# A transformer layer on eight cores: the second attention shifted by one stage against the hidden products, and the first sub-tile's lo part moved up

## Chip, cores and metric

The kernel runs on the 8 cores of one Trainium2 chip. Each core takes 16 of 128 graphs of 64 nodes, so 1024 rows of 512 numbers, and no core waits for another. The metric is the device time of the slowest core in microseconds, the median of the runs shown.

## The reference

One pre-norm transformer layer, in float32, with attention masked by each graph's adjacency:

```python
nx = _layernorm(x, ln1_g, ln1_b)
q, k, v = nx @ Wq + bq, nx @ Wk + bk, nx @ Wv + bv          # 8 heads of 64
scores = jnp.einsum('bqhd,bkhd->bhqk', q, k) / np.sqrt(HEAD_DIM)
scores = jnp.where(adj_mask[:, None, :, :], scores, NEG)
attn = jax.nn.softmax(scores, axis=-1)
out = jnp.einsum('bhqk,bkhd->bqhd', attn, v).reshape(B, S, H) @ Wo + bo
x = x + out
nx = _layernorm(x, ln2_g, ln2_b)
mlp = jax.nn.gelu(nx @ W1 + b1, approximate=False) @ W2 + b2
return x + mlp
```

## The kernel before

**Tiles.** A core's 1024 rows are two tiles of 512, each of four sub-tiles of 128 rows (two graphs); sub-tiles 0 to 3 are the first tile, 4 to 7 the second. Layer norm runs a sub-tile at a time: VectorE takes the row statistics (`row_stats`), mean and variance (`mean_and_variance`), GpSimd raises the variance to −1/2 (`norm_power`, the rows' rstd), VectorE makes z (`normalise`), TensorE transposes z into the bank ps_zT (`turn`), ScalarE reads that out with gain and bias (`full_zT`). The number in a turn's or a norm's call counts through: 0 to 7 are the first layer norm, 8 to 11 the second one of the first tile, 12 to 15 that of the second tile.

**Products.** float32 products are made of three passes over float32r parts: each operand is cut into a hi part (ScalarE, `cut_hi`, `hi_zT`, `left_hi`, `hi_h`) and a lo part (GpSimd `cut_lo` and `left_lo`, VectorE `lo_zT`, `lo_o`, `cut_h`, `right_sum` and `right_lo` for the combined operands), and `three` (lines 1207 to 1211) issues hi·lo, hi·hi, lo·hi.

**Attention of a sub-tile.** TensorE: `scores` into ps_pair; VectorE: `apply_mask`, `shift` (row maximum and subtraction); ScalarE: `exps`; VectorE: `divide` (sum, reciprocal, product); TensorE: `transpose_probs` into ps_pT; ScalarE: `out_pT`; TensorE: `attend` into ps_o; ScalarE and VectorE: `out_o`, `lo_o`; TensorE: `project_out`; VectorE: `residual`, then the statistics of the second layer norm.

**The stretch that the change concerns** (105 to 152 us of the profile). The first tile's rows go through W1 with a product that is combined as in a Strassen scheme: eight hidden products, each of two halves (`hidden_half(q, 0)`, `(q, 1)`, six matmuls each; ScalarE saves the first half with `snapshot`, the sum with `stash`). They fill TensorE while the second tile's four sub-tiles go through attention. In turn t (1 to 3), before: transposes of sub-tile 4+t's probabilities, the turn of an earlier sub-tile, the scores of the next one, two first halves, attend of 4+t, two second halves, projection of 4+t. After the loop follow turn 14, `down(0)`, `down(1)` (W2 products, twelve matmuls each), turn 15, and `down(2)` to `down(6)`. `right_sum` prepares the second tile's combined operands, `sums(j)` and `left_lo(j)` (GpSimd) those of W1; they are first used by `p6(0)` behind `down(6)`.

**What sets the order.** Each engine's program is written out by hand, in a function of its own, and an engine runs it in order; semaphores tie them together. The two banks `ps_unit` alternate through the list `STREAM` (lines 48 to 55): a step that writes a bank waits until the step two places earlier in the list has been read out. GpSimd's program (lines 527 to 598) mixes norm_power, weight cuts and the sums, so an operation that waits holds up all behind it.

Of the kernel before, what the change touches and what calls it, by code (L numbers as in the profile page):

```python
# [51 lines left out]
for t in range(SL):  # L52
    STREAM += [("hidden", 2 * t), ("hidden", 2 * t + 1), ("project", SL + t)]
# [23 lines left out]
def build_program():  # L77
# [27 lines left out]
    with ctx:  # L105
# [360 lines left out]
        def _(pool):  # L466
# [101 lines left out]
            norm_power(SUBS + SL + 1)
# [1 line left out]
            norm_power(SUBS + SL + 2)  # L570
# [2 lines left out]
            norm_power(SUBS + SL + 3)
# [326 lines left out]
        def _(dve):  # L900
# [677 lines left out]
```

## Time and profile before

| | |
|---|---|
| time, median of 3 runs | 293.26 us (293.07 to 294.58) |
| the profiled execution | 293.43 us, of which the slowest core's span is 291.8 us |
| spans of the eight cores | 290.6 to 291.8 us |
| granted clock of TensorE | 1.000 to 0.998 of full speed on all cores |
| busy share of the span | TensorE 97%, VectorE 59%, GpSimd 53%, ScalarE 50% |

The profile is of core 1, the slowest. Its times count from the start of that core's span. A matmul's record is longer than its slot, since matmuls are pipelined; the distance from one start to the next is the slot.

### The profile page before, as it was taken

What the parts mean: (1) busy time and instruction counts of PE and PEld (TensorE: products, weight loads), DVE (VectorE), ACT (ScalarE), POOL (GpSimd) and SP (SyncE); (2) the same over time, 40 slices, a digit from 0 to 9 for tenths busy, and PEclk for the clock granted to TensorE, in tenths of its full rate; (3) what the DMA queues carried; (4) which work ended last, traced back from release to release, by engine and by line L of the source; (5) the groups of instructions that cost most, each with busy time, mean ns of one, the idle gap of its engine ahead of it and who ended that gap; (6) DMA issues with size and microseconds to landing.
All of it is one profiled execution on the core that took longest, in us unless ns stands there. A gap on an engine that the chain in (4) does not pass through costs nothing.

```text
span 291.8 us, 5355 instructions; the slowest of 8 cores (290.6 to 291.8 us)
## 1 busy us (share of the span) xinstructions
PE 283.3 (97%) x1741; PEld 229.8 (79%) x1741; DVE 171.5 (59%) x268; ACT 147.1 (50%) x280; POOL 155.9 (53%) x128
## 2 busy tenths in 40 slices
PE   6799999999999999999999999999999999999995
PEld 5588888887877877777877888888888888888884
DVE  3787611566574667768689646574856644323233
ACT  2776289242465656568977627415135443333230
POOL 1626934990044007949750895998979995000000
PEclk9999999999999999999999999999999999999999
DMA  5998200004004000260496003040645300000003
GB/s 153 305 284 255 71 0 3 0 2 146 2 1 147 0 2 0 70 180 7 130 252 196 0 0 110 3 145 0 144 147 144 146 0 0 2 1 0 0 0 144
DMA packets 16298, 23.29 MB, mean 80 GB/s; under 512 B 1416, under 2 KB 8720, under 8 KB 16272
## 3 DMA queue, kind: packets, MB, share of 16 engines
q1 hardware_dynamic: 16256, 22.96, 26.0%
q8 instruction: 14, 0.23, 0.3%
q14 instruction: 12, 0.10, 0.1%
q10 hardware_dynamic: 16, 0.00, 0.0%
HBM read 20.86 MB, written 2.10 MB: 79 GB/s over the span
## 4 chain that ended last, share of the span: by engine, by line
PE 89%; DMA 5%; POOL 2%; DVE 1%; SPq 1%; issue 1%; DVEq 0%; POOLq 0%
PE ps_unit L1209 14%; PE ps_unit L1211 13%; PE ps_unit L1210 13%; PE ps_o L1209 5%; PE ps_o L1211 5%; PE ps_o L1210 5%; PE ps_pair L1209 5%; PE ps_pair L1211 4%; PE ps_pair L1210 4%; PE ps_unit L1275 3%; PE ps_pT L1209 2%; PE ps_pT L1211 2%; PE ps_pT L1210 2%; DMA rows<-x 2%; DMA left_raw<-W 2%; PE ps_o L1333 1%
## 5 line engine op out<-in xcount | busy, mean ns | idle before, releaser
L501 POOL TENSOR_TENSOR left_raw<-left_raw,left_raw 128x512 f32<-128x512 f32 x24 | 34.2, 1432 | 15.3 <-DVE T_lo L1029 9.6
L482 POOL TENSOR_TENSOR w_lo<-w_raw,w_hi 128x512 fp32r<-128x512 f32 x24 | 33.1, 1401 | 17.1 <-ACT w_hi L607 17.1
L1008 DVE TENSOR_TENSOR h_lo<-h,h_hi 128x512 fp32r<-128x512 f32 x24 | 24.8, 1034 | 21.6 <-ACT h_hi L707 21.3
L524 POOL TENSOR_TENSOR left_part<-left_raw,left_part 128x512 fp32r<-128x512 f32 x20 | 27.5, 1401 | 6.5 <-ACT left_part L718 6.5
L707 ACT ACTIVATE h_hi<-h 128x512 fp32r<-128x512 f32 x23 | 14.5, 632 | 29.0 <-PE ps_o L1211 28.1
L476 POOL TENSOR_TENSOR rstd<-var_eps,neg_half 128x1 f32<-128x1 f32 x16 | 10.1, 636 | 34.5 <-DVE var_eps L914 32.7
L1209 PE MATMUL ps_o<-w_lo,h_hi 128*128 128x512 f32 x64 | 24.9, 389 | 0.0
L1211 PE MATMUL ps_o<-w_hi,h_lo 128*128 128x512 f32 x64 | 24.9, 389 | 0.0
L1210 PE MATMUL ps_o<-w_hi,h_hi 128*128 128x512 f32 x64 | 24.9, 389 | 0.0
L695 ACT ACTIVATE h<-h,cols_sb 128x512 f32<-128x512 f32 x16 | 11.5, 716 | 23.9 <-DVE h L1044 23.9
L718 ACT ACTIVATE left_part<-left_raw 128x512 fp32r<-128x512 f32 x20 | 11.6, 622 | 16.4 <-POOL left_raw L501 16.4
L1008 DVE TENSOR_TENSOR h_lo<-snap,h_hi 128x512 fp32r<-128x512 f32 x8 | 5.9, 742 | 17.0 <-ACT h_hi L707 17.0
L907 DVE BATCH_NORM_STATS2 stats<-rows 128x6 f32<-128x512 f32 x16 | 11.1, 691 | 6.2 <-DMA rows<-x 5.4
L1211 PEld LDWEIGHTS ps_o<-w_hi,h_lo 128*128 128x128 f32 x64 | 12.0, 188 | 2.5
L1210 PEld LDWEIGHTS ps_o<-w_hi,h_hi 128*128 128x128 f32 x64 | 12.0, 188 | 2.5
L1209 PEld LDWEIGHTS ps_o<-w_lo,h_hi 128*128 128x128 f32 x64 | 12.0, 188 | 2.5
L607 ACT ACTIVATE w_hi<-w_raw 128x512 fp32r<-128x512 f32 x24 | 13.8, 623 | 0.0
L623 ACT ACTIVATE yT_full<-ps_zT,cols_sb 128x128 f32<-128x128 f32 x32 | 12.0, 460 | 2.7 <-PE ps_zT L1290 2.6
L1209 PE MATMUL ps_unit<-zT_lo,wk_hi 128*128 128x512 f32 x32 | 13.1, 410 | 0.0
L1209 PE MATMUL ps_pair<-w_lo,h_hi 128*128 128x512 f32 x32 | 12.8, 399 | 0.2
L1209 PE MATMUL ps_unit<-zT_lo,wq_hi 128*128 128x512 f32 x32 | 12.8, 400 | 0.0
L1209 PE MATMUL ps_unit<-wo_lo,oT_hi 128*128 128x512 f32 x32 | 12.5, 392 | 0.0
(194 smaller groups left out, 811.2 us busy)
## 6 DMA issues: line engine op xcount, KB each, us to landing
left_raw<-W SPq DMA_DIRECT2D x28, 256.0 KB, 4.6
w_raw<-W SPq DMA_DIRECT2D x16, 256.0 KB, 6.5
rows<-x SPq DMA_DIRECT2D x8, 256.0 KB, 8.4
w_raw<-W SPq DMA_DIRECT2D x2, 1024.0 KB, 6.2
out<-rows SPq DMA_DIRECT2D x8, 256.0 KB, 2.2
wv_raw<-Wv SPq DMA_DIRECT2D x4, 256.0 KB, 6.6
wq_raw<-Wq SPq DMA_DIRECT2D x4, 256.0 KB, 8.1
wk_raw<-Wk SPq DMA_DIRECT2D x4, 256.0 KB, 8.8
```

The costliest lines, as they stand in the source:

```text
L482: pool.tensor_tensor(lo, raw, hi.bitcast(FP32), ALU.subtract).then_inc(w_ready_pool, 1)
L501: pool.tensor_tensor(out[:, :, :], a[:, :, :], b[:, :, :], sign).then_inc(left_sums, 1)
L524: pool.tensor_tensor(lo[:, :, :], raw[:, :, :], hi[:, :, :].bitcast(FP32), ALU.subtract)\
L607: act.activation(hi, raw, ACT.Copy).then_inc(w_hi_ready, 1)
L623: act.activation(full[:, c, :], turned(m)[:, c, :], ACT.Identity, bias=beta_col[:, c:c + 1], scale=g_col[:, c:c + 1]).then_inc(zT_full_rea ...
L695: ins = act.activation(h_rows(r), h_rows(r), ACT.Gelu, bias=b1_col[:, c:c + 1])
L707: act.activation(h_hi[:, r % 2, :], h_rows(r), ACT.Copy).then_inc(late_h_hi_ready, 1)
L718: act.activation(hi[:, :, :], raw[:, :, :], ACT.Copy).then_inc(left_hi_ready, 1)
L1008: dve.tensor_tensor(h_lo[:, q % 2, :], h_rows(q), h_hi[:, q % 2, :].bitcast(FP32), ALU.subtract)\
L1209: pe.matmul(ps, lhs_hi, rhs_lo, start=start, stop=False, skip_group_check=adds_on)
L1210: pe.matmul(ps, lhs_hi, rhs_hi, start=False, stop=False, skip_group_check=adds_on)
L1211: return pe.matmul(ps, lhs_lo, rhs_hi, start=False, stop=stop, skip_group_check=adds_on)
```

## The change

**The start.** VectorE makes the lo part of the first sub-tile (`lo_zT(0)`) right behind its full columns, ahead of the statistics of the third. ScalarE makes its two full columns ahead of the weight cuts V1 to V3. TensorE's first V product takes hi·hi and lo·hi for three chunks, then for the fourth, then hi·lo for all four, and the turn of sub-tile 1 comes one matmul earlier.

**The second attention.** Attend of sub-tile n moves to the head of the next turn, in front of the next sub-tile's transposes, and its projection behind that turn's second halves. The first halves of the next pair come behind the projection. Projections 4 to 6 now write ps_zT, the turns' bank, and wait until ScalarE has read the last turn out of it; projection 7 writes ps_unit[0] and stands between the two parts of down(0). The projections leave `STREAM`, so the hidden products alone alternate the ps_unit banks. VectorE's mask and shift come one sub-tile earlier against oT_lo and residual; the z of sub-tiles 4 and 5 comes right behind their variance, and right_sum(13) stands ahead of residual(7).

The place where GpSimd cuts, sums and raises variances, from the W1 sums on. An `rstd` row is a norm_power, `left_raw` rows are sums(0), `left_part` rows left_lo(0), `w_2_lo` the cut of W2's chunk 2. Before:

```order
L501 TENSOR_TENSOR left_raw_101<-left_raw_98,left_raw_99 128x512
L501 TENSOR_TENSOR left_raw_99<-left_raw_99,left_raw_100 128x512
L501 TENSOR_TENSOR left_raw_98<-left_raw_99,left_raw_98 128x512
L476 TENSOR_TENSOR rstd<-var_eps,neg_half 128x1
L524 TENSOR_TENSOR left_part_138<-left_raw_98,left_part_139 128x512
L524 TENSOR_TENSOR left_part_141<-left_raw_101,left_part_142 128x512
L524 TENSOR_TENSOR left_part_140<-left_raw_100,left_part_143 128x512
L476 TENSOR_TENSOR rstd<-var_eps,neg_half 128x1
L482 TENSOR_TENSOR w_2_lo<-w_2_raw,w_2_hi 128x512
L482 TENSOR_TENSOR w_3_lo<-w_3_raw,w_3_hi 128x512
L482 TENSOR_TENSOR w_4_lo<-w_4_raw,w_4_hi 128x512
L482 TENSOR_TENSOR w_5_lo<-w_5_raw,w_5_hi 128x512
```

After, from norm_power(13) on:

```order
L481 TENSOR_TENSOR rstd<-var_eps,neg_half 128x1
L506 TENSOR_TENSOR left_raw_101<-left_raw_98,left_raw_99 128x512
L506 TENSOR_TENSOR left_raw_99<-left_raw_99,left_raw_100 128x512
L506 TENSOR_TENSOR left_raw_98<-left_raw_99,left_raw_98 128x512
L481 TENSOR_TENSOR rstd<-var_eps,neg_half 128x1
L529 TENSOR_TENSOR left_part_138<-left_raw_98,left_part_139 128x512
L529 TENSOR_TENSOR left_part_141<-left_raw_101,left_part_142 128x512
L529 TENSOR_TENSOR left_part_140<-left_raw_100,left_part_143 128x512
L481 TENSOR_TENSOR rstd<-var_eps,neg_half 128x1
L487 TENSOR_TENSOR w_2_lo<-w_2_raw,w_2_hi 128x512
L487 TENSOR_TENSOR w_3_lo<-w_3_raw,w_3_hi 128x512
L487 TENSOR_TENSOR w_4_lo<-w_4_raw,w_4_hi 128x512
```

Each norm_power has moved up by one group of work: 13 ahead of the sums, 14 ahead of left_lo, 15 ahead of the cuts of W2's chunks 2 to 7.

VectorE behind the projection of sub-tile 7. `rows` is the residual, `z` a normalised sub-tile, `yT_full` and `t_raw` the four operations of a right_sum, `h_lo` a cut_h. Before, residual(7), its statistics, h_lo(1), z(15), h_lo(2), right_sum(13), h_lo(3):

```order
L996 TENSOR_TENSOR rows<-ps_unit,rows 128x512
L907 BN_STATS stats<-rows 128x6
L912 BN_AGGR moments<-stats 128x2
L914 TENSOR_SCALAR var_eps<-moments 128x1
L1008 TENSOR_TENSOR h_lo<-h,h_hi 128x512
L921 TENSOR_SCALAR z<-rows,moments,rstd 128x512
L1008 TENSOR_TENSOR h_lo<-h,h_hi 128x512
L1016 TENSOR_TENSOR yT_full<-yT_full 128x2x128
L1017 TENSOR_TENSOR yT_full<-yT_full 128x2x128
L1019 TENSOR_TENSOR t_raw<-yT_full 128x2x128
L1021 TENSOR_TENSOR yT_full<-yT_full,t_raw 128x2x128
L1008 TENSOR_TENSOR h_lo<-h,h_hi 128x512
```

After, z(14), right_sum(13), residual(7), its statistics, z(15), h_lo(2) and h_lo(3):

```order
L929 TENSOR_SCALAR z<-rows,moments,rstd 128x512
L1024 TENSOR_TENSOR yT_full<-yT_full 128x2x128
L1025 TENSOR_TENSOR yT_full<-yT_full 128x2x128
L1027 TENSOR_TENSOR t_raw<-yT_full 128x2x128
L1029 TENSOR_TENSOR yT_full<-yT_full,t_raw 128x2x128
L1004 TENSOR_TENSOR rows<-ps_unit,rows 128x512
L915 BN_STATS stats<-rows 128x6
L920 BN_AGGR moments<-stats 128x2
L922 TENSOR_SCALAR var_eps<-moments 128x1
L929 TENSOR_SCALAR z<-rows,moments,rstd 128x512
L1016 TENSOR_TENSOR h_lo<-h,h_hi 128x512 x2
```

The four operations of right_sum(13) have moved from behind h_lo(2) to in front of residual(7), and both h_lo behind z(15).

ScalarE around turn 13 (`yT_full` is the read-out of the turn, `probsT` that of the transposed probabilities, `oT_hi` that of attend, `snap` a first half). Before:

```order
L607 ACTIVATE w_2_hi<-w_2_raw 128x512
L607 ACTIVATE w_3_hi<-w_3_raw 128x512
L661 ACTIVATE probsT<-ps_pT 128x512
L623 ACTIVATE yT_full<-ps_zT,cols_sb 128x128 x4
L674 ACTIVATE snap<-ps_unit 128x512 x2
L667 ACTIVATE oT_hi<-ps_o 128x4x64 x2
L607 ACTIVATE w_4_hi<-w_4_raw 128x512
```

After:

```order
L679 ACTIVATE snap<-ps_unit 128x512 x2
L612 ACTIVATE w_2_hi<-w_2_raw 128x512
L612 ACTIVATE w_3_hi<-w_3_raw 128x512
L672 ACTIVATE oT_hi<-ps_o 128x4x64 x2
L666 ACTIVATE probsT<-ps_pT 128x512
L628 ACTIVATE yT_full<-ps_zT,cols_sb 128x128 x4
L686 ACTIVATE h<-ps_unit,cols_sb 128x512
```

The snapshots and the read-out of attend have moved in front of the turn's read-out, behind which TensorE's projection 6 now waits.

The diff, cut to its core:

```diff
-for t in range(SL):
-    STREAM += [("hidden", 2 * t), ("hidden", 2 * t + 1), ("project", SL + t)]
+STREAM += [("hidden", q) for q in range(2 * SL)]
...
+        def project_bank(n):
+
+            if n < SL:
+                return ps_unit[BANK["project", n]][:, :]
+            return zT_bank if n < SUBS - 1 else ps_unit[0][:, :]
...
             act.wait_ge(zT_done, 1)
             first_columns(transposed_rows(0)[0], first_hi_act)
+            first_columns(transposed_rows(0)[2], first_full_act)
             for c in range(1, KC):
                 cut_hi(V_CHUNK + c)
-            first_columns(transposed_rows(0)[2], first_full_act)
...
             for t in range(1, SL):
                 n = SL + t
+                out_o(n - 1)
                 out_pT(n)
                 if t > 1:
                     full_zT(SUBS + SL + t - 2)
-                snapshot(2 * t)
-                snapshot(2 * t + 1)
-                out_o(n)
+                stash(2 * t)
                 if t < SL - 1:
                     exps(n + 1)
                 else:
-                    cut_hi(W2_CHUNK + 4)
-                    cut_hi(W2_CHUNK + 5)
-                stash(2 * t)
+                    gelu(0)
+                    out_o(SUBS - 1)
+                stash(2 * t + 1)
...
             first_columns(transposed_rows(0)[2], first_full_dve)
+            lo_zT(0)
             row_stats(2)
             mean_and_variance(2)
-            lo_zT(0)
...
+            apply_mask(SL + 1)
+            shift(SL + 1)
+            divide(SL + 1)
             for n in range(SL, SUBS - 1):
-                apply_mask(n + 1)
-                shift(n + 1)
+                if n < SUBS - 2:
+                    apply_mask(n + 2)
+                    shift(n + 2)
                 lo_o(n)
...
                 if t == 0:
-                    products = [(0, 0, c) for c in range(KC)] + [(0, 1, c) for c in range(KC - 1)]
-                    products += [(1, 0, c) for c in range(KC)] + [(0, 1, KC - 1)]
+                    products = [(0, 0, c) for c in range(KC - 1)] + [(1, 0, c) for c in range(KC - 1)]
+                    products += [(0, 0, KC - 1), (1, 0, KC - 1)] + [(0, 1, c) for c in range(KC)]
...
             def project_out(n):
                 pe.wait_ge(oT_ready, n + 1)
-                await_bank(("project", n))
+                if n < SL:
+                    await_bank(("project", n))
+                elif n < SUBS - 1:
+                    pe.wait_ge(zT_full_ready, KC * (SUBS + n - 1))
+                else:
+                    pe.wait_ge(stash_out, 2 * SL)
...
             for t in range(1, SL):
                 n = SL + t
+                attend(n - 1)
                 transpose_probs(n)
+                if t < SL - 1:
+                    scores(n + 1)
                 if t > 1:
                     turn(SUBS + SL + t - 2)
+                hidden_half(2 * t, 1)
                 if t < SL - 1:
-                    scores(n + 1)
-                hidden_half(2 * t, 0)
-                hidden_half(2 * t + 1, 0)
-                attend(n)
-                hidden_half(2 * t, 1)
-                hidden_half(2 * t + 1, 1)
-                project_out(n)
-
+                    hidden_half(2 * t + 1, 1)
+                project_out(n - 1)
+                if t < SL - 1:
+                    hidden_half(2 * t + 2, 0)
+                    hidden_half(2 * t + 3, 0)
+            attend(SUBS - 1)
+            hidden_half(2 * SL - 1, 1)
+            down(0, range(SL // 2))
+            project_out(SUBS - 1)
             turn(SUBS + SL + 2)
-            down(0)
+            down(0, range(SL // 2, SL))
             down(1)
```

## Rows read from the trace of the kernel before

**Rows 1.** The page: busy us and share; one group: busy, mean ns, idle before.
```profile
PE 283.3 (97%) x1741; PEld 229.8 (79%) x1741; DVE 171.5 (59%) x268; ACT 147.1 (50%) x280; POOL 155.9 (53%) x128
...
L476 POOL TENSOR_TENSOR rstd<-var_eps,neg_half 128x1 f32<-128x1 f32 x16 | 10.1, 636 | 34.5 <-DVE var_eps L914 32.7
```

**Rows 2.** TensorE's waits: line, releaser, total us, times, longest.
```profile
PE ps_zT L1290 <- DVE z L921: 1.3, 2, 0.8
```

**Rows 3.** Chain of waits from 128 us: start, us, what.
```profile
132.67 0.96 POOL rstd L476
133.73 1.45 DVE z L921
...
135.43 0.63 PE ps_zT L1290 x4
...
145.09 0.44 PE ps_zT L1290 x4
```

**Rows 4.** TensorE's timeline: start, us, engine, line, operation, tiles, count.
```profile
105.92 0.69 PE L1308 MATMUL ps_pair<-kT,qT 64*64 64x64 f32 x32
...
138.72 0.69 PE L1333 MATMUL ps_o<-probsT,v 64*64 64x64 f32 x32
139.34 0.50 PE L1209 MATMUL ps_unit<-yT_lo,w_hi 128*128 128x512 f32 x1
139.68 0.39 PE L1210 MATMUL ps_unit<-yT_hi,w_hi 128*128 128x512 f32 x1
139.91 0.40 PE L1211 MATMUL ps_unit<-yT_hi,w_lo 128*128 128x512 f32 x1
```

**Rows 5.** VectorE's timeline, 98 to 172 us.
```profile
98.43 0.55 DVE L921 TENSOR_SCALAR z<-rows,moments,rstd 128x512 f32<-128x512 f32 x1 [0.15 <-POOL rstd L476]
...
108.94 0.75 DVE L987 TENSOR_TENSOR oT_lo<-ps_o,oT_hi 128x256 fp32r<-128x256 f32 x2
...
123.87 0.69 DVE L996 TENSOR_TENSOR rows<-ps_unit,rows 128x512 f32<-128x512 f32 x1 [0.36 <-PE ps_unit L1211]
...
125.75 0.15 DVE L914 TENSOR_SCALAR var_eps<-moments 128x1 f32<-128x1 f32 x1
...
137.77 0.41 DVE L1017 TENSOR_TENSOR yT_full<-yT_full 128x256 f32<-128x256 f32 x1
...
138.62 1.32 DVE L1021 TENSOR_TENSOR yT_full<-yT_full,t_raw 128x256 f32<-128x256 f32 x1
...
149.88 1.78 DVE L1008 TENSOR_TENSOR h_lo<-h,h_hi 128x512 fp32r<-128x512 f32 x1
...
162.46 3.47 DVE L1029 TENSOR_TENSOR T_lo<-yT_full,T_hi 128x512 fp32r<-128x512 f32 x2
```

**Rows 6.** GpSimd's timeline (POOL), the same stretch.
```profile
133.60 3.97 POOL L524 TENSOR_TENSOR left_part<-left_raw,left_part 128x512 fp32r<-128x512 f32 x3
...
148.39 2.72 POOL L482 TENSOR_TENSOR w_lo<-w_raw,w_hi 128x512 fp32r<-128x512 f32 x2
160.69 4.69 POOL L501 TENSOR_TENSOR left_raw<-left_raw,left_raw 128x512 f32<-128x512 f32 x3 [9.58 <-DVE T_lo L1029]
```

**Rows 7.** ScalarE's timeline (ACT), the same stretch.
```profile
134.34 1.13 ACT L607 ACTIVATE w_hi<-w_raw 128x512 fp32r<-128x512 f32 x2
135.38 0.57 ACT L661 ACTIVATE probsT<-ps_pT 128x512 f32<-128x512 f32 x1
136.15 1.51 ACT L623 ACTIVATE yT_full<-ps_zT,cols_sb 128x128 f32<-128x128 f32 x4 [0.19 <-PE ps_zT L1290]
...
138.88 0.60 ACT L674 ACTIVATE snap<-ps_unit 128x512 f32<-128x512 f32 x1 [0.74 <-PE ps_unit L1211]
139.54 0.66 ACT L667 ACTIVATE oT_hi<-ps_o 128x256 fp32r<-128x256 f32 x2
```

**Rows 8.** ScalarE's timeline at the start, core 1 (the profiled one).
```profile
9.04 1.97 ACT L607 ACTIVATE wv_hi<-wv_raw 128x512 fp32r<-128x512 f32 x3 [0.47 <-DMA wv_raw<-Wv]
```

**Rows 9.** The same place on core 5.
```profile
9.31 1.73 ACT L607 ACTIVATE wv_hi<-wv_raw 128x512 fp32r<-128x512 f32 x3
```

More of the change, by code:

```diff
@@ L559, in _ @@
             for k in range(KC):
+                if k == KC - 1:
+                    norm_power(SUBS + SL)
                 cut_lo(W1_CHUNK + KC + k)
-                if k == 1:
-                    norm_power(SUBS + SL)
                 if k < SL - 1:
@@ L566, in _ @@
             cut_lo(W2_CHUNK + 1)
+            norm_power(SUBS + SL + 1)
             sums(0)
[L568 removed]
+            norm_power(SUBS + SL + 2)
             left_lo(0)
[L570 removed]
+            norm_power(SUBS + SL + 3)
             for c in range(2, 6):
                 cut_lo(W2_CHUNK + c)
[L573 removed]
             cut_lo(W2_CHUNK + 6)
@@ L811, in _ @@
             snapshot(1)
-            out_o(SL)
             stash(0)
             exps(SL + 1)
+            stash(1)
             cut_hi(W1_CHUNK + KC)
             cut_hi(W1_CHUNK + KC + 1)
-            stash(1)
-            cut_hi(W1_CHUNK + KC + 2)
-            cut_hi(W1_CHUNK + KC + 3)
+            snapshot(2)
+            snapshot(3)
             for t in range(1, SL):
                 n = SL + t
+                out_o(n - 1)
                 out_pT(n)
@@ L830, in _ @@
                 else:
-                    cut_hi(W2_CHUNK + 4)
-                    cut_hi(W2_CHUNK + 5)
-                stash(2 * t)
+                    gelu(0)
+                    out_o(SUBS - 1)
+                stash(2 * t + 1)
+                if t == 1:
+                    cut_hi(W1_CHUNK + KC + 2)
+                    cut_hi(W1_CHUNK + KC + 3)
+                if t < SL - 1:
+                    snapshot(2 * t + 2)
+                    snapshot(2 * t + 3)
                 if t == 1:
@@ L846, in _ @@
             hi_h(1)
+            left_hi(0)
             full_zT(SUBS + SL + 2)
+            cut_hi(W2_CHUNK + 4)
+            cut_hi(W2_CHUNK + 5)
             gelu(2)
@@ L995, in residual @@
                 dve.wait_ge(bo_added, n + 1)
-                dve.tensor_tensor(rows[:, n, :], ps_unit[BANK["project", n]][:, :], rows[:, n, :], ALU.add).then_inc(x1_ready, 1)
+                dve.tensor_tensor(rows[:, n, :], project_bank(n), rows[:, n, :], ALU.add).then_inc(x1_ready, 1)
             def cut_h(q):
@@ L1132, in _ @@
             divide(SL)
+            apply_mask(SL + 1)
+            shift(SL + 1)
+            divide(SL + 1)
             for n in range(SL, SUBS - 1):
-                apply_mask(n + 1)
-                shift(n + 1)
+                if n < SUBS - 2:
+                    apply_mask(n + 2)
+                    shift(n + 2)
                 lo_o(n)
-                divide(n + 1)
-                if n > SL:
-                    normalise(SUBS + n - 1)
+                if n < SUBS - 2:
+                    divide(n + 2)
+                else:
+                    right_sum(SUBS + SL)
+                    cut_h(0)
                 residual(n)
                 row_stats(SUBS + n)
+                if n == SUBS - 2:
+                    lo_o(SUBS - 1)
                 mean_and_variance(SUBS + n)
-            right_sum(SUBS + SL)
-            lo_o(SUBS - 1)
+                if n < SUBS - 2:
+                    normalise(SUBS + n)
+            cut_h(1)
             normalise(2 * SUBS - 2)
-            cut_h(0)
+            right_sum(SUBS + SL + 1)
             residual(SUBS - 1)
@@ L1150, in _ @@
             mean_and_variance(2 * SUBS - 1)
-            cut_h(1)
             normalise(2 * SUBS - 1)
             cut_h(2)
-            right_sum(SUBS + SL + 1)
             cut_h(3)
@@ L1343, in project_out @@
                         await_weight(pe, O_CHUNK + c)
-                    ins = three(ps_unit[BANK["project", n]][:, :], oT_hi[:, c, :], oT_lo[:, c, :], wo[0][:, c, :], wo[1][:, c, :],
+                    ins = three(project_bank(n), oT_hi[:, c, :], oT_lo[:, c, :], wo[0][:, c, :], wo[1][:, c, :],
                                 c == 0, c == KC - 1)
@@ L1467, in _ @@
             warm_up(WARM_UP[1])
-            first_v(0, 2)
+            first_v(0, 1)
             first_v(1, 2)
```

11 lines of the change are left out of this document (5 added, 6 removed).

## The prediction

> **What bounds the kernel now.** The page's first part has TensorE busy for 97% of the span [rows 1], so only TensorE's own gaps can be won, and any new gap is paid in full. The list of what TensorE waited for comes next: after the warm-up its largest entry is the wait for z, 1.3 us in two places [rows 2]. The chain of waits shows one of the two: TensorE stands at a turn (four transposes of a normalised sub-tile) until VectorE's z, which stood behind GpSimd's rstd [rows 3], and by the program's order that stands behind GpSimd's sums of W1 quarters. By TensorE's timeline one 128x512 matmul has a slot of 0.23 us (139.68 to 139.91), so a half of a hidden product (6 matmuls) is 1.38 and a projection (12) 2.7 us; a 32-fold small group (scores, attend) takes 0.62, and of the two slots behind it the first is 0.34 instead of 0.23 [rows 4]; a turn or the transposes of the probabilities take 0.44 [rows 3]. In slots the gap at the turn is 0.72 us, and five shorter ones of 0.1 to 0.3 us between 112 and 158 us add 0.8 (differences of starts in that timeline, less the slots): 1.5 us that the change could take away there.
>
> Last I read VectorE against GpSimd. A z of 128x512 takes 0.55 us with GpSimd idle (98.43) and 1.45 with GpSimd at work (133.73) [rows 3, 5]; a quarter of a right-hand sum 0.41 (137.77) and 1.32 (138.62), an h_lo 1.78 (149.88), two T_lo 3.47 (162.46) [rows 5]. Each of the long ones ends 0.2 to 0.6 us after the end of a GpSimd instruction of 1.3 to 1.6 us [rows 6]. Operations with one operand in PSUM keep their time: residual 0.69, two oT_lo 0.75 [rows 5].
>
> The Trainium skill says why (SBUF — State Buffer, section "Who interferes with whom"): VectorE and GpSimd share one pair of ports as an exclusive lock for a whole instruction; VectorE operations with two SBUF inputs or in a two-port mode need it, and the loser fully blocks. The trace agrees on which operations suffer. By a strict reading z would end its whole 0.55 after GpSimd and not some 0.25, and the sum below would be about 2 us higher.
>
> **The change, part by part.** I lay its order out from 105.9 us of the profile of before; up to there the attention is the same.
>
> *Start.* VectorE's lo of the first sub-tile no longer stands behind the third x tile, but ScalarE now makes two full columns (0.8 us) ahead of three weight cuts. On core 1 ScalarE idles 0.47 us in front of these for a DMA [rows 8], so the columns are half free; on core 5 it doesn't [rows 9], so the cuts, GpSimd's lo of them, the rstd behind these and the next z come up to 0.7 us later. From −0.1 (core 5) to 0.65 us (core 1); the slowest core counts, and I take a gain of 0.3.
>
> *Small groups.* Attend now stands by the transposes, so in three turns one slot of 0.34 behind a small group becomes 0.23: 0 to 0.33, taken 0.25; nothing if a transpose pays the same.
>
> *Projection 4.* It now follows two halves. After the scores' start TensorE is there in 0.62 + 0.11 + 12 x 0.23 = 3.5 us. VectorE has mask, maximum, subtraction and oT_lo in front of it: from the scores' start (105.92) to the end of oT_lo (109.69) 3.77 [rows 4, 5], 0.25 until TensorE starts (as from z to the turn [rows 3]), so 4.0, and up to 0.4 more if the subtraction meets GpSimd. Loss 0.5 to 0.9, taken 0.6.
>
> *Turn 12 and projection 5.* Counted from projection 4's end: 0.33 to the residual, 2.03 to the end of the variance (123.87 to 125.90) [rows 5], 0.15 + 0.64 for rstd [rows 1], 0.1, z 0.55 to 1.45, 0.25: 4.1 to 5.0. TensorE's cover is two halves, attend, transposes, scores: 2.76 + 0.62 + 0.44 + 0.62 and 0.2 between them, 4.6. Loss 0 to 0.4, taken 0.25: a weight cut is queued right behind the rstd, so I take the contended z. Projection 5 has this turn as more cover: 0.
>
> *Turn 13 and projection 6.* No scores here, so the cover is 3.9 and turn 13 loses up to 0.9 (the sums of W1 now stand behind the rstd and start just as z does). But projection 6 writes the turns' bank, and waits until ScalarE has read turn 13 out. ScalarE's queue there is snapshot 0.6, two cuts 1.13, out_o 0.66, out_pT 0.57, then the read-out of 1.51 [rows 7], each starting some 0.1 before the last one's end: from 0.25 behind the second half (133.9) to about 138.35, TensorE at 138.55. Without losses it would stand there at 137.05: 1.5 for turn and projection together, 1.3 to 1.7 by the queue; 0.55 with a free ScalarE (0.72 + 1.51 + 0.2 against 0.5 + 1.38).
>
> *Projection 7, turn 14.* Out_o(7) stands behind the gelu table's load and gelu(0), and is just in time: 0 to 0.4, taken 0.2. Projection 7 ends at 147.6.
>
> *Turn 15.* VectorE has right_sum(13) ahead of residual(7). GpSimd, which stood waiting for the rstd of sub-tile 14, begins its three left_lo only at 146.2 (4.0 us [rows 6]). The four operations of the sum meet them one by one and end near 151.2 instead of 148.4; then 2.03 + 0.15 + 0.64 + 0.1 + 1.45 + 0.25: turn 15 at 155.8. TensorE is there at 152.5 (turn 14 and 18 matmuls after 147.6, and 0.3). Loss 3.3; none where nothing meets. Taken 3.0, a little under it.
>
> *down(2).* h_lo(2) is now behind z(15), at 155.5, and meets the second of six W2 cuts that GpSimd runs in a row (1.36 each, [rows 6]): 1.45 + 0.25 gives 157.2. TensorE is ready at 156.2: 0.2 to 1.1, taken 1.0.
>
> *down(4).* VectorE owes h_lo(3), eight sum operations, h_lo(4). Before, GpSimd was idle there, from 151.1 to 160.7 us [rows 6]; now four cuts are left, so four operations take 1.45 (156.9 to 162.7), five 0.4, h_lo(4) 0.7 (165.4), start 165.65. TensorE is ready at 157.2 + 24 x 0.23 = 162.7. Loss 2.95, taken 2.7; 0 without contention. Behind it TensorE is the bound again, and the T and left parts that follow keep their distances, so the shift reaches the end.
>
> Losses 0.6 + 0.25 + 1.5 + 0.2 + 3.0 + 1.0 + 2.7 = 9.25; gains 1.5 (old gaps) + 0.25 + 0.3 = 2.05; net 7.2. On the profiled execution (293.43, span 291.8) that is 300.6; it stands 0.17 above the median of 293.26, so 300.4 for the median.
>
> **The rivals.**
> A, not slower: GpSimd is not in VectorE's way. Its place is VectorE's queue from 146 to 163 us, its price some 0.9 us for each operation that meets a GpSimd instruction, and it decides from about four such operations on (3 us). With none, turns 12 and 15 and down(4) lose nothing and down(2) 0.2: 0.5 + 1.5 + 0.2 + 0.2 − 2.05 = 0.35, 293.6. For it: 0.41 also occurs in the trace; against it: z, h_lo and T_lo [rows 3, 5].
> B, half of it: z(15) is late, but right_sum(13) mostly slips through (turn 15 loses 1.5) and the cuts are over before the last sums (down(4) 0): 0.6 + 0.25 + 1.5 + 0.2 + 1.5 + 0.7 − 2.05 = 2.7: 296.
> C, faster: A, and ScalarE's read-out of turn 13 comes free because the two cuts in front of it (1.13) fall into a pause: projection 6 loses 0.55 or less: 0.35 − 0.95 = −0.6, and with 0.5 less at projection 4 and 0.35 more at the start −1.45: 291.8. It needs every price at its lowest.
> D, the sooner lo does nothing, as on core 5: 300.7, inside the range.
>
> **How the numbers follow.** Forecast (297.5 to 302.3) 0.55, B (294.7 to 297.5) 0.23, A (291.8 to 294.7) 0.13, C 0.05, above 302.3 0.04. The range 294.5 to 302.3 leaves A, C and the top out. About 0.5% (1.5 us) can be told from no change: faster 0.05, same 0.13, slower 0.82.
>
> **What would show it.** In the profile after: TensorE's list of waits led by z at a turn (turn 15 about 3 us) and by h_lo at down(4); a gap of about 0.6 ahead of projection 4, and ahead of projection 6 one that ends with ScalarE's read-out; the operations of the right sums between 147 and 163 us at 1.3 us apiece; GpSimd idle from about 138 to 145 us and busy from 152 to 162. If the sums take 0.41 there, A or C holds, and the forecast is wrong by its two largest terms.

## The result, and the profile after

| | before | after |
|---|---|---|
| time, median | 294.24 us (293.07 to 296.30, 6 runs) | 304.57 us (303.99 to 306.24, 6 runs) |
| ratio, 95% interval | | 1.037 (1.034 to 1.040) |
| the profiled execution | 293.43 us | 304.82 us |
| spans of the cores | 290.6 to 291.8 us | 301.2 to 303.3 us |
| start of the first hidden product, by core | 102.0 to 102.7 us | 102.4 to 104.5 us |
| first hidden product to the first product behind down(6), by core | 62.7 us on six cores, 63.5 on cores 1 and 4 | 72.9 to 73.1 us |

The change costs 10.9 us by the ratio, 10.3 by the medians; the forecast was 7.2 us. Times and ratios leave out the few runs in which two or more cores of one die had a mean granted clock below 0.91 (below: attention_only's run of 324.33 us, before_z's of 332.93 and two of the kernel before). The last line of the table, worked out from the starts of two matmuls in each core's TensorE timeline, says where: 10.2 us (9.5 on cores 1 and 4) lie between the first hidden product and the product behind down(6). Behind that product the slowest core needs 125.8 us in both kernels. Ahead of the first hidden product the slowest cores differ as well: it starts at 104.48 us on core 5 of after and at 102.52 on core 1 of before. On core 5 ScalarE stood waiting for the first chunk of Wv:

```profile
9.50 0.63 ACT L612 ACTIVATE wv_hi<-wv_raw 128x512 fp32r<-128x512 f32 x1 [4.18 <-DMA wv_raw<-Wv]
```

On the seven other cores of after this wait is 0.16 to 2.29 us, and on core 1 of before 1.62.

The page of after (busy us, share and count of each engine; the clock in 40 slices) answers to [rows 1]: TensorE is busy for 4 us more, though it computes the same, and in slice 22 its clock is at half.

```profile
PE 287.5 (95%) x1741; PEld 232.6 (77%) x1741; DVE 177.0 (58%) x268; ACT 146.5 (48%) x280; POOL 156.1 (51%) x128
...
PEclk9899999999999999999995999999999999999999
```

TensorE's waits between 105 and 180 us on core 5, the slowest (line, releaser, total us, times, longest). They answer to [rows 2]: of the 1.3 us for z before, 0.6 lay in this stretch; now it is 4.3, of which one wait is 3.1, and h_lo, oT_lo and the read-out of a turn are new.

```profile
PE ps_zT L1305 <- DVE z L929: 4.3, 3, 3.1
PE ps_pair L1224 <- DVE h_lo L1016: 1.3, 2, 1.0
PE ps_zT L1224 <- DVE oT_lo L995: 1.1, 2, 0.9
PE ps_zT L1224 <- ACT yT_full L628: 0.4, 1, 0.4
```

VectorE on core 5 (timeline: start, us, engine, line, operation), ahead of projection 4 and around turn 15. They answer to [rows 5].

```profile
117.81 1.23 DVE L981 TENSOR_TENSOR probs<-probs,rowmax 128x512 f32<-128x512 f32 x1
```

```profile
149.23 1.53 DVE L929 TENSOR_SCALAR z<-rows,moments,rstd 128x512 f32<-128x512 f32 x1
150.69 1.49 DVE L1024 TENSOR_TENSOR yT_full<-yT_full 128x256 f32<-128x256 f32 x1
152.10 1.51 DVE L1025 TENSOR_TENSOR yT_full<-yT_full 128x256 f32<-128x256 f32 x1
153.54 0.41 DVE L1027 TENSOR_TENSOR t_raw<-yT_full 128x256 f32<-128x256 f32 x1
...
157.23 1.41 DVE L929 TENSOR_SCALAR z<-rows,moments,rstd 128x512 f32<-128x512 f32 x1 [0.80 <-POOL rstd L481]
158.56 3.43 DVE L1016 TENSOR_TENSOR h_lo<-h,h_hi 128x512 fp32r<-128x512 f32 x2
161.91 1.50 DVE L1024 TENSOR_TENSOR yT_full<-yT_full 128x256 f32<-128x256 f32 x1
```

GpSimd's timeline on the same core answers to [rows 6].

```profile
136.59 0.55 POOL L481 TENSOR_TENSOR rstd<-var_eps,neg_half 128x1 f32<-128x1 f32 x1 [6.79 <-DVE var_eps L922]
...
147.61 0.55 POOL L481 TENSOR_TENSOR rstd<-var_eps,neg_half 128x1 f32<-128x1 f32 x1 [6.32 <-DVE var_eps L922]
149.19 4.15 POOL L529 TENSOR_TENSOR left_part<-left_raw,left_part 128x512 fp32r<-128x512 f32 x3 [1.02 <-ACT left_part L723]
...
157.09 8.88 POOL L487 TENSOR_TENSOR w_lo<-w_raw,w_hi 128x512 fp32r<-128x512 f32 x6
```

Read the two side by side. left_lo runs from 149.19 to 153.34, and z and the first two operations of right_sum(13) take 1.5 us each until then; the third, at 153.54, takes 0.41. GpSimd's six cuts run from 157.09 to 165.97, and z(15), both h_lo and the first three operations of right_sum(14) take 1.4 to 1.7 us each. GpSimd had stood idle for 6.32 us ahead of 147.61.

ScalarE's timeline ahead of projection 6 answers to [rows 7]: the two cuts, out_o and out_pT stand in front of the read-out, which begins at 139.65 and ends at 141.15; projection 6 starts at 141.29.

```profile
137.55 1.14 ACT L612 ACTIVATE w_hi<-w_raw 128x512 fp32r<-128x512 f32 x2
138.59 0.65 ACT L672 ACTIVATE oT_hi<-ps_o 128x256 fp32r<-128x256 f32 x2
139.12 0.61 ACT L666 ACTIVATE probsT<-ps_pT 128x512 f32<-128x512 f32 x1
139.65 1.50 ACT L628 ACTIVATE yT_full<-ps_zT,cols_sb 128x128 f32<-128x128 f32 x4
```

TensorE's timeline from turn 15 on, and the row of the stretch 158.89 to 166.00 from the view by windows (us, busy and count of PE, PEld, DVE, ACT, POOL, then granted clock, DMA share, GB/s):

```profile
158.89 0.69 PE L1305 MATMUL ps_zT<-ident,z 128*128 128x128 f32 x4 [3.12 <-DVE z L929]
160.56 0.77 PE L1224 MATMUL ps_pair<-w_lo,h_hi 128*128 128x512 f32 x1 [0.97 <-DVE h_lo L1016]
161.12 0.63 PE L1225 MATMUL ps_pair<-w_hi,h_hi 128*128 128x512 f32 x1
...
165.39 0.63 PE L1226 MATMUL ps_o<-w_hi,h_lo 128*128 128x512 f32 x1
165.82 0.56 PE L1224 MATMUL ps_pair<-w_lo,h_hi 128*128 128x512 f32 x1
...
169.17 0.47 PE L1224 MATMUL ps_pair<-w_lo,h_hi 128*128 128x512 f32 x1 [0.28 <-DVE h_lo L1016]
```

```profile
158.89:166.00 7.11, 6.13 (x17) 4.70 (x18) 7.11 (x5) 2.02 (x5) 7.07 (x5) 0.53 0.64 214
```

Turn 15 waited 3.12 us, down(2) 0.97. Behind that the granted clock is at the lower of the two levels (0.53 of full speed in the mean of that stretch), and the twelve matmuls of down(2), from 160.56 to 165.82, take 5.26 us and not 2.76. At 165.82 the clock is back. The forecast had no such stretch.

### The profile page after: what moved, and what is told of

Its sections match the earlier page's. It is cut to its first block, busy times and chain, and to the rows that moved or that the text cites. A ratio compares the mean times of both kernels' runs of the same rounds, so it can differ in the third digit from the quotient of the medians.

```text
span 303.3 us, 5357 instructions; the slowest of 8 cores (301.2 to 303.3 us)
## 1 busy us (share of the span) xinstructions
PE 287.5 (95%) x1741; PEld 232.6 (77%) x1741; DVE 177.0 (58%) x268; ACT 146.5 (48%) x280; POOL 156.1 (51%) x128
## 4 chain that ended last, share of the span: by engine, by line
PE 85%; DVE 4%; issue 4%; ACT 3%; DMA 2%; SPq 0%; DVEq 0%; ACTq 0%
PE ps_unit L1224 13%; PE ps_unit L1226 12%; PE ps_unit L1225 12%; PE ps_unit L1290 4%; PE ps_o L1226 4%; PE ps_o L1225 4%; PE ps_o L1224 4%; PE ps_pair L1224 4%; PE ps_pair L1226 4%; PE ps_pair L1225 4%; DMA wv_raw<-Wv 2%; PE ps_zT L1224 2%; PE ps_zT L1226 2%; PE ps_zT L1225 2%; PE ps_pT L1225 2%
## 5 line engine op out<-in xcount | busy, mean ns | idle before, releaser
L487 POOL TENSOR_TENSOR w_lo<-w_raw,w_hi 128x512 fp32r<-128x512 f32 x24 | 33.8, 1432 | 19.6 <-ACT w_hi L612 19.6
L1016 DVE TENSOR_TENSOR h_lo<-h,h_hi 128x512 fp32r<-128x512 f32 x24 | 25.8, 1077 | 22.7 <-ACT h_hi L712 22.5
L957 DVE TENSOR_TENSOR zT_lo<-zT_full,zT_hi 128x512 fp32r<-128x512 f32 x8 | 5.5, 692 | 13.4 <-ACT zT_hi L642 10.8
```

The source lines that it names most:

```text
L487: pool.tensor_tensor(lo, raw, hi.bitcast(FP32), ALU.subtract).then_inc(w_ready_pool, 1)
L1016: dve.tensor_tensor(h_lo[:, q % 2, :], h_rows(q), h_hi[:, q % 2, :].bitcast(FP32), ALU.subtract)\
```

## Experiments

Each kernel's time stands beside a run of the kernel before on the same chip; "interval" is the stretch of the table's last line.

**Each half of the change alone.** start_only is before with the change's start:

```diff
 first_columns(transposed_rows(0)[0], first_hi_act)
+first_columns(transposed_rows(0)[2], first_full_act)
 for c in range(1, KC):
     cut_hi(V_CHUNK + c)
-first_columns(transposed_rows(0)[2], first_full_act)
...
+lo_zT(0)
 row_stats(2)
 mean_and_variance(2)
-lo_zT(0)
```

It also has the new order of the first V product.

> The kernel before with the change's start alone (lo of the first sub-tile sooner, full columns ahead of the weight cuts, the new order of the first V product, the turn one matmul earlier). Theory 1, the start costs: in the profile of after the first Q product began at 23.7 to 25.8 us on the eight cores, before at 23.35 to 23.9, because GpSimd's lo of the V chunks and the rstd behind them come later; so +0.4 to +1.2 us against the kernel before. Theory 2, the forecast: those late starts are late DMAs, and the sooner lo gains 0 to 0.5 us.

attention_only is after with the start of before.

> The changed kernel with the start of before. From the first hidden product to the first of the combined products every core took 10.2 us longer than before. Theory 1 (start costs 0.4 to 1.2): about 303.5 us, 10.2 above the kernel before. Theory 2 (the start gains up to 0.5): 304.6 to 305.

Measured: start_only 1.002 (1.0002 to 1.004), 0.6 us more than before, interval 62.7 us; attention_only 304.73 us, 1.037 (1.033 to 1.042), interval 72.9 to 73.0 us. The second attention carries the loss of the interval whole. The start, which I had put down as a gain of 0.3 us, is a small loss by start_only. The time of attention_only does not bear that out: it lies where its second theory, a gain, put it. The 95% interval of its ratio spans 2.5 us, so how much of the start's loss is in after stays open. What start_only loses by is seen on VectorE of core 0; GpSimd's row follows:

```profile
10.05 1.72 DVE L949 TENSOR_TENSOR zT_lo<-zT_full,zT_hi 128x512 fp32r<-128x512 f32 x1 [0.31 <-DVE zT_full L927]
11.69 0.68 DVE L907 BATCH_NORM_STATS2 stats<-rows 128x6 f32<-128x512 f32 x1
```

```profile
9.94 2.98 POOL L482 TENSOR_TENSOR wv_lo<-wv_raw,wv_hi 128x512 fp32r<-128x512 f32 x2 [1.12 <-ACT wv_hi L607]
```

The lo part, moved up, now runs while GpSimd cuts V's chunks and takes 1.72 us; the statistics of the third sub-tile, which started at 10.73 us on this core before, start at 11.69. The first Q product follows at 24.14 us in the mean of the eight cores, against 23.57. The cores bear this out: on 4 and 7, where the lo part takes 0.7 us, these statistics start 0.4 and 0.7 us sooner than before and the first Q product 0.2 us later and 0.2 sooner; on the six others, where it takes 1.36 to 1.82, the statistics start 0.9 to 1.5 us later and the product 0.5 to 1.0.

**start_lo**: start_only without ScalarE's part; the diff is against start_only.

```diff
-first_columns(transposed_rows(0)[2], first_full_act)
 for c in range(1, KC):
     cut_hi(V_CHUNK + c)
+first_columns(transposed_rows(0)[2], first_full_act)
```

> The kernel before with the start of after on VectorE and TensorE alone (lo of the first sub-tile sooner, the new order of the first V product); ScalarE cuts the V chunks ahead of its two columns, as before. Theory 1 (in start_only, 1.0021, it was ScalarE's later weight cuts that cost): 0 to 0.4 us less than before, ratio 0.9985 to 1.0. Theory 2 (TensorE's new order of the first product costs): ratio 1.001 to 1.003, as start_only.

Measured: 1.0115 (1.0085 to 1.0144). Both theories fell: the loss is larger than either had it. VectorE, core 0:

```profile
11.30 0.86 DVE L949 TENSOR_TENSOR zT_lo<-zT_full,zT_hi 128x512 fp32r<-128x512 f32 x1 [1.41 <-ACT zT_full L629]
```

The lo part waits 1.41 us for ScalarE's full columns, which now stand behind its cuts, and everything behind it on VectorE waits too. So the run adds a wait of its own, and the two moves belong together. That ScalarE's move did not cost start_only's 0.6 us is seen rather from its cores 4 and 7, which have this move too and lost 0.2 us at most.

**filled_wait**: attention_only with 13 matmuls of 128x512 ahead of turn 15, whose result nobody reads.

```diff
 down(1)
+for k in range(13):
+    own = slice(k % SL * P, (k % SL + 1) * P)
+    pe.matmul(ps_unit[1][:, :], w2[0][0][:, own], w2[1][0][:, :], start=True, stop=True)
 turn(SUBS + SL + 3)
```

> attention_only with 13 matmuls of 128x512 on an idle bank (result unused) in front of turn 15, about 3.0 us of work where TensorE waits 3.1 us for z. Theory 1, the clock follows the wait and VectorE's debt stands behind it: the granted clock stays at 1.0, the 12 matmuls of down(2) take 0.23 instead of 0.43 us (-2.4), but h_lo(4) comes no sooner, so TensorE stands ahead of down(4) for 2.5 to 3 us instead of 0.3: the time within 0.5 us of attention_only. Theory 2, the slow clock is a pure loss: 2.4 to 2.6 us below attention_only. Theory 3, the clock has nothing to do with the wait: down(2) still at 0.43 us a matmul, time as attention_only.

Measured: 305.77 us, 1.041 (1.037 to 1.045), which is 1.0 us above attention_only, where the first theory allowed 0.5. TensorE's waits on core 1, one of three cores whose clock stayed at 1.0:

```profile
PE ps_pair L1224 <- DVE h_lo L1016: 4.0, 2, 2.9
PE ps_zT L1305 <- DVE z L929: 1.4, 3, 0.8
```

Turn 15 waits 0.2 us instead of 3.1, and down(4) now 2.94 instead of 1.3. On the three cores with a full clock the interval is 73.0 to 73.1 us, the same as with the lower clock (72.9 to 73.0). So the clock's fall took nothing there: it used up time that VectorE needed anyway until h_lo(4). On the other five cores the clock fell later, behind the wait at down(4) (0.72 to 0.74 in the mean of the 6.1 us from there), where nothing behind it covers it, and the interval is 74.5 to 74.7; the longer time goes with them. The first theory holds for the mechanism, and missed this fall.

**free_port**: attention_only in which GpSimd writes zeros for left_lo(0) and the lo parts of W2's chunks 2 to 7.

```diff
+if W2_CHUNK + 2 <= k < W2_CHUNK + 8:
+    pool.memset(lo.bitcast(FP32), 0.0).then_inc(w_ready_pool, 1)
+    return
 pool.tensor_tensor(lo, raw, hi.bitcast(FP32), ALU.subtract).then_inc(w_ready_pool, 1)
...
+if j == 0:
+    pool.memset(lo[:, :, :].bitcast(FP32), 0.0).then_inc(left_ready, 1)
+    continue
```

> attention_only, but GpSimd's three left_lo(0) and its six lo cuts of W2 chunks 2 to 7 are replaced by filling these lo parts with zero, which reads nothing from SBUF (the lo parts of these operands are left out of the sums). Theory 1, GpSimd's reads hold VectorE up: the operations of right_sum(13) take 0.41 instead of 1.5 us, turn 15 waits 0 to 1 us instead of 3.1, the clock stays at 1.0, down(2) and down(4) wait 0.3 at most; 6.5 to 8 us below attention_only, some 296. Theory 2, the order on VectorE alone costs it: right_sum(13) ahead of residual(7) keeps turn 15 waiting 2 to 3 us and the time stays within 2 us of attention_only.

Measured: 299.19 us, 1.018 (1.015 to 1.022), 5.5 us less than attention_only, where the first theory had 6.5 to 8. The interval is 66.3 to 66.4 us on cores 4 and 6 and 68.8 to 69.0 on the six others. GpSimd and VectorE on core 2, one of the six:

```profile
150.21 1.74 POOL L533 MEMSET left_part<- 128x512 f32 x3 [1.00 <-ACT left_part L729]
...
155.13 2.86 POOL L488 MEMSET w_lo<- 128x512 f32 x6
```

```profile
150.29 0.73 DVE L935 TENSOR_SCALAR z<-rows,moments,rstd 128x512 f32<-128x512 f32 x1
150.94 0.41 DVE L1030 TENSOR_TENSOR yT_full<-yT_full 128x256 f32<-128x256 f32 x1
...
155.29 2.98 DVE L935 TENSOR_SCALAR z<-rows,moments,rstd 128x512 f32<-128x512 f32 x1 [0.80 <-POOL rstd L481]
```

The sums are back at 0.41 us, down(4) doesn't wait any more, turn 14 neither. But z(15) lasted until behind the last of six memsets, 2.98 us; on core 4 it took 1.11, and z(14), which began behind the first of the three other memsets, 0.73. A memset has no input, as its rows show. The Trainium skill (SBUF — State Buffer, "Who interferes with whom") states that an operation with two SBUF inputs contends only with a GpSimd instruction that reads SBUF, and that tensor_scalar can enter a two-port mode, which contends with GpSimd. These rows agree with both halves: the sums ran through the memsets of 150.21 to 151.95, z did not through those of 155.13.

On the six cores with the long z turn 15 still waits 2.3 us and the clock falls behind it (0.89 in the mean of 155 to 170 us), which the first theory did not have; on cores 4 and 6 it stays at 1.0. What is left of the loss there, 3.6 us of interval, lies mostly ahead of 148 us, where this run changes nothing: projection 4 waits 0.9 us, turn 13 0.75, projection 6 0.35. The memsets are also shorter than the operations in their place (1.74 us for three instead of 4.15, 2.86 for six instead of 8.88). So for the sums of right_sum(13), which ran beside them, the run shows that it is the reading that counts; for down(4), whose sums came behind the last memset, it doesn't tell reading from length.

**z_alone**: attention_only, GpSimd behind the rstd of 13, 14 and 15 waits for z.

```diff
 norm_power(SUBS + SL + 1)
+pool.wait_ge(z_ready, SUBS + SL + 2)
 sums(0)
 norm_power(SUBS + SL + 2)
+pool.wait_ge(z_ready, SUBS + SL + 3)
 left_lo(0)
 norm_power(SUBS + SL + 3)
+pool.wait_ge(z_ready, SUBS + SL + 4)
```

> attention_only with one kind of edit: GpSimd, behind the rstd of sub-tiles 13, 14 and 15, waits until VectorE has made that z, and only then begins its sums, left_lo and W2 cuts. z should take 0.55 to 0.7 instead of 1.4 to 1.5 us in both theories. Theory 1 (the loss is VectorE's whole debt against GpSimd's work, not the z operations): turn 13's wait of 0.75 goes, but projection 6 then waits 1.1 instead of 0.36 for ScalarE; turn 14's 0.45 goes, but turn 15 still waits 2.5 to 2.8; GpSimd's cuts end some 0.7 later, so down(4) starts no sooner: 304.3 to 305.5 against 305.0 of attention_only. Theory 2 (the contended z are themselves the loss): 0.75 + 0.45 + 0.87 = 2.1 less: 302.5 to 303.3.

Measured: 305.06 us, against attention_only's 304.73. On core 4:

```profile
PE ps_zT L1308 <- DVE z L932: 2.8, 1, 2.8
PE ps_pair L1227 <- DVE h_lo L1019: 2.3, 1, 2.3
PE ps_zT L1227 <- ACT yT_full L631: 1.2, 1, 1.2
```

The three z took 0.55 us, and nothing was won: projection 6 waits 1.2 for ScalarE in place of turn 13's 0.75, turn 15 still 2.8, and down(4) 2.3. The first theory holds, with its numbers.

**sums_early**: attention_only, right_sum(13) behind right_sum(12), into 1.4 us in which VectorE was idle and GpSimd too.

```diff
 right_sum(SUBS + SL)
+right_sum(SUBS + SL + 1)
 cut_h(0)
...
-right_sum(SUBS + SL + 1)
 residual(SUBS - 1)
```

> attention_only with right_sum(13) moved on VectorE from behind z(14) to right behind right_sum(12), where VectorE idled 1.4 us and GpSimd is done with its sums. Theory 1: the four operations take 0.41 each there; turn 15's wait falls from 3.1 to 0 to 0.3 us; but GpSimd's six cuts (151.5 to 160 us on core 4) still meet the eight operations of right_sum(14) and (15), so down(4) waits some 3 us: its start goes from 166.8 to about 164, the time to 302. Theory 2 (only the wait at turn 15 and the clock's fall behind it are the loss): no fall, down(4) waits under 0.5, and the time is 299.0 to 300.0.

Measured: 300.88 us, 1.026 (1.021 to 1.030); interval 69.7 us on seven cores, 3.2 less. Core 4:

```profile
PE ps_pair L1224 <- DVE h_lo L1016: 2.4, 2, 2.2
PE ps_zT L1305 <- DVE z L929: 1.2, 2, 0.8
```

The wait at turn 15 is gone, and down(2), which was to wait little, waits 2.2: h_lo(2) meets the cuts. Behind it the clock of this core falls (0.76 in the mean of 156 to 163 us), and down(4) waits 0.2. On cores 3 and 5 the clock stays at 1.0, and down(4) waits 1.9 and 1.7, on core 3:

```profile
164.53 0.47 PE L1224 MATMUL ps_pair<-w_lo,h_hi 128*128 128x512 f32 x1 [1.87 <-DVE h_lo L1016]
```

The interval is 69.7 us on these two as on the five whose clock fell at down(2): again the lower clock took only what VectorE needed anyway. So the 3 us that I expected at down(4) came as 2.2 at down(2) and 1.9 at down(4). The interval fell by the 3 us expected and some 7 us of loss are left in it; the time lies between the two theories.

**mended, mended2, mended3**: after's attention with the order on VectorE, GpSimd and ScalarE put right step by step. The expectations name every move; the core of mended:

```diff
+lo_o(n)
 apply_mask(n + 2)
 shift(n + 2)
-lo_o(n)
...
+right_sum(SUBS + SL + 1)
+normalise(2 * SUBS - 2)
 cut_h(1)
-normalise(2 * SUBS - 2)
-right_sum(SUBS + SL + 1)
...
+pool.wait_ge(z_ready, SUBS + SL + 2)
 sums(0)
+cut_lo(W2_CHUNK + 2)
+cut_lo(W2_CHUNK + 3)
 norm_power(SUBS + SL + 2)
...
+pool.wait_ge(right_sums, 3 * SL)
-for c in range(2, 6):
+for c in range(4, 6):
     cut_lo(W2_CHUNK + c)
```

> attention_only with its order mended on three engines: VectorE makes oT_lo ahead of the next mask, right_sum(13) ahead of z(14), h_lo(2) ahead of z(15), right_sum(14) ahead of h_lo(3); GpSimd cuts W2's chunks 2 and 3 in its pause ahead of the rstd of sub-tile 14, waits for z behind the rstds of 13 to 15, and for right_sum(14) ahead of the last four cuts; ScalarE cuts W2's chunks 2 and 3 behind gelu(0) and makes the read-out of turn 14 and h_hi(2) ahead of its other cuts. Theory 1 (the loss is nothing but VectorE's order against GpSimd's and ScalarE's, as the terms of the sum had it): projection 4 and turns 12 to 15 wait under 0.2 us, projection 6 0.3, down(2) to down(4) under 0.3 each, granted clock 1.0: 292 to 294. Theory 2 (the attention one stage deeper costs by itself, whatever the order around it): above 296.

> mended with its four remaining waits (projection 6 0.36, projection 7 0.43, turn 15 0.7, down(4) 2.35 us) taken on: ScalarE reads turn 13 out ahead of the transposed probabilities of sub-tile 7; GpSimd waits for h_lo(0) before it cuts W2's chunks 2 and 3, makes only two of the three left_lo ahead of the rstd of sub-tile 15 and the third behind the cuts, and of the last four cuts makes one behind right_sum(14) and three behind right_sum(15). Theory 1 (every wait behind the change was one of order): none of these four waits is left above 0.2 us, from the first hidden product to the first product behind down(6) it is 62.5 to 63.2 us (62.7 on most cores before, 73.0 after the change), and the time is 293 to 294.5, that of before: what the deeper attention could win, before had not lost. Theory 2 (the deeper arrangement frees TensorE of more than before's waits): under 292.5. Theory 3 (GpSimd's work, put off, is met again further on): above 295.

> mended2 with the wait at down(5) taken on: ScalarE makes h_hi(5), (6) and (7) and VectorE h_lo(5), (6) and (7) each one group of T parts sooner, and GpSimd's third left_lo waits for h_lo(6). Theory 1 (with this no debt of VectorE is left that TensorE meets): only projection 6's 0.36 us is left, 62.7 to 63.5 us from the first hidden product to the first behind down(6) (65.0 in mended2, 62.7 on most cores before), 293.5 to 294.8. Theory 3 (the debt walks on, as it did from turn 15 to down(4) and from there to down(5)): a wait of 1 to 2 us at down(6) or at the first product behind it, 295.3 to 296.5.

| | time, ratio (95%) | interval on most cores | 
|---|---|---|
| mended | 298.19 us, 1.017 (1.014 to 1.021) | 66.4 to 66.5 us |
| mended2 | 296.29 us, 1.008 (1.005 to 1.011) | 65.0 us |
| mended3 | 294.84 us, 1.006 (1.004 to 1.007) | 62.8 to 63.0 us |

TensorE's waits behind 110 us on core 4, mended first:

```profile
PE ps_pair L1228 <- DVE h_lo L1021: 2.3, 1, 2.3
PE ps_zT L1309 <- DVE z L934: 0.7, 1, 0.7
PE ps_unit L1228 <- DVE oT_lo L1000: 0.4, 1, 0.4
PE ps_zT L1228 <- ACT yT_full L634: 0.4, 1, 0.4
```

mended2:

```profile
PE ps_pair L1235 <- DVE h_lo L1028: 2.1, 1, 2.1
PE ps_zT L1235 <- ACT yT_full L638: 0.4, 1, 0.4
```

mended3:

```profile
PE ps_unit L1236 <- POOL left_part L529: 0.9, 1, 0.9
PE ps_zT L1236 <- ACT yT_full L639: 0.4, 1, 0.4
```

In mended the waits at projection 4 and at turns 13 and 14 are gone and turn 15 waits 0.7 us; but down(4) waits 2.3 us for h_lo(4), which the first theory did not have: the time falls into the second theory's range, though the two versions that follow show that order alone was left to mend. In mended2 that wait is gone, and down(5) waits 2.1 for h_lo(5); its third theory held. In mended3 that is gone, the interval is that of before, as its first theory had it, and a wait of 0.9 us for GpSimd's left part has come up at 204 us, where before had none. Behind the interval mended3 needs 127.2 us where before needs 125.9, which is nearly all of its 1.5 us. The debt walked on each time, and each time it was smaller. With every wait in the interval taken away except projection 6's 0.36, the deeper attention stands at 62.9 us against 62.7: it has nothing to win that before had lost, except the 0.7 us at turn 13 of cores 1 and 4.

**before_z and before_z13**: the kernel before, GpSimd waiting for z behind the rstds of 13 and 15, or of 13 alone.

> The kernel before with two waits on GpSimd: behind the rstd of sub-tile 13 and of 15 it waits until VectorE has made that z, then goes on with left_lo and the cuts. Theory: z(13) and z(15) take 0.55 instead of 1.45; the wait of 0.5 us at turn 13 (cores 1 and 4) and that of 0.2 to 0.4 at down(2) (six cores) go; 0.2 to 0.7 us less, a ratio of 0.9975 to 0.9995. Rival: GpSimd's work comes 0.6 us later and is met elsewhere: 0 to 0.5 us more.

> The kernel before with one wait: GpSimd, behind the rstd of sub-tile 13, waits until VectorE has made that z before it goes on with left_lo; the wait at sub-tile 15, which in before_z brought h_lo(2) and (3) 0.7 us late, is not there. Theory: the wait of 0.5 us at turn 13 goes where it occurs (cores 1 and 4 of the profile before), nothing else moves: 0 to 0.5 us less than before, ratio 0.998 to 1.0. Rival: left_lo, 0.6 later, is met by right_sum(12): turn 14 late, 0.3 us more.

Measured: before_z 1.003 (1.0001 to 1.006), before_z13 1.000 (0.997 to 1.003). In before_z turn 13's wait went and down(4) waited 0.7 us for h_lo(4) on all cores, interval 63.3; the rival held. In before_z13 the interval is 62.7 to 63.0 on all cores, and the time doesn't show it. No version found here is faster than before.

## Why the prediction was right, and where it was wrong

The sign, the place and the mechanism held: VectorE's queue behind GpSimd, from turn 15 to down(4). Rivals A and C, in which GpSimd is not in VectorE's way, are excluded by the rows at 150.69 to 164 us, and by free_port; B by turn 15's 3.12 us and filled_wait's 2.94. D was out by its premise: the start was no gain. The time, 304.57 us, lies 2.3 us above the range.

Term by term, in slots of TensorE on core 5 (starts in its timeline less the slots of the work between):

| step | forecast loss | measured |
|---|---|---|
| projection 4 | 0.6 | 1.09 |
| turn 12 | 0.25 | 0.21 |
| projection 5 | 0 | 0.38 |
| turn 13 and projection 6 | 1.5 | 0.97 + 0.52 = 1.49 |
| projection 7 and turn 14 | 0.2 | 0 + 0.61 |
| turn 15 | 3.0 | 3.28 |
| down(2) | 1.0 | 1.23 |
| down(4) | 2.7 | 0.44, and 2.50 in down(2)'s slow matmuls |
| sum | 9.25 | 11.23 |

With the gains of the forecast (1.5 for the old gaps, 0.25 for the small groups) the measured losses give 11.23 − 1.75 = 9.48; core 1 before needed 63.48 us, core 5 after 72.95, so 9.47. The gains were right, taken together, and the losses 2.0 short.

**Where it failed.** The step that failed is the sizing of the sum's terms, and the sign of the start's. First, three of the small terms. "Loss 0.5 to 0.9, taken 0.6" at projection 4: the subtraction met GpSimd and took 1.23 us, the "up to 0.4 more" that stood in the text and was not taken. "Projection 5 has this turn as more cover: 0": it waits 0.2 for oT_lo and loses 0.38 in slots. "Taken 0.2" at projection 7 and turn 14: projection 7 was in time, but z(14) stood behind h_lo(1), which waited 1.15 us for ScalarE, and behind left_lo. Together 1.3 us. Second, turn 15, down(2) and down(4) were each taken 0.2 to 0.3 under what came out; for turn 15 and down(4) I had worked out 3.3 and 2.95 and then taken 3.0 and 2.7, where 3.28 and 2.94 were measured. Third, "I take a gain of 0.3" at the start: start_only lost 0.6, as a lo part moved into GpSimd's time takes 1.72 us. I read contention against VectorE from 98 us on and did not apply it to the start.

In the profiled executions the forecast was 300.6 and 304.82 us came out, 4.2 more, and the traces divide that without a rest: 2.0 in the interval, and 2.3 at the start, where the slowest core came 1.96 us later instead of 0.3 sooner. Of these 1.96 start_only shows some 0.6 as the change's own. The rest is not shown to be the change's: on this core the first chunk of Wv came late (4.18 us of waiting), the lo part, 0.69 us long there, waited 2.51 for ScalarE's columns behind that chunk, and with the start of before the latest core's first hidden product stands anywhere from 102.7 to 105.5 us in the eleven profiles here. So about 1.4 us of the miss, and with it more than half of the 2.3 by which the time left the range, may be chance.

The clock's fall is the one event the forecast did not have, and the term down(4) looks missized for it: 0.44 instead of 2.7. filled_wait shows that the sum was right all the same: with a full clock down(4) waits 2.94 us and the interval doesn't change.

**Right by its steps:** turn 12, turn 13 with projection 6 to 0.01 us, ScalarE's queue ahead of the read-out in the order named, GpSimd idle ahead of left_lo (141.3 to 147.6 us, on a core that began some 2 us late), the sums at 1.5 us where 1.3 was named. GpSimd's cuts, busy from 157.1 to 166.0, came later than the 152 to 162 that was named.

## What to carry to other kernels

When two engines keep each other waiting, count the operations that one engine owes before the consumer's next need, each at its contended price, and follow that debt past the first wait: here each mended wait came back at the next consumer, from turn 15 at down(2) and down(4), then at down(5), then at a left part. Where a sum has been worked out step by step, take the worked value; rounding each term down by a tenth, and leaving the small terms near their lower ends, missed 2 us of 11. And before a pipeline is made one stage deeper, add up what the shallower one loses: here it was 0 to 0.7 us, so that even a deeper order without a wait had nothing to bring.

## What the runs showed of the hardware that I had not expected

- A wait of 3.12 us and one of 0.97 on TensorE, with turn 15's four transposes between, were followed by the lower clock, 0.53 of full speed in the mean of 158.89 to 166.00; a matmul of 128x512 then has a slot of 0.43 us instead of 0.23. In filled_wait, where turn 15 waited 0.2 to 0.3 us and down(2) still 1.0, this stretch stayed at 1.0 on all eight cores. The same wait is not always followed by a fall: behind 2.9 to 3.0 us at down(4) of filled_wait the clock fell on five cores and stayed at 1.0 on three, and behind 2.2 to 2.3 us at down(2) of sums_early it fell on five and stayed on three. What decides between them the runs don't show.
- The lower clock cost nothing where VectorE was the bound behind it (interval 73.0 us with and without, and 69.7 in sums_early with and without), and 1.4 to 1.6 us where it was not (mended2: 65.0 and 66.4; filled_wait: 73.1 and 74.6).
- A z of 0.55 us that came behind GpSimd's first of six memsets stood for all six, 2.98 us, on six cores, and took 1.11 on core 4 and 0.73 behind the first of three, while operations with two inputs in SBUF ran through three others at 0.41.
